# A graph layer on one core: normalizing the first gathered rows in place, and finishing the output inside the loop

## The edit

The first 16 gathers fetch rows of x itself, not of h, so they wait for no normalization; each of these four blocks is then normalized where it lies (`raw_statistics` on VectorE, `raw_normalize` on ScalarE). GpSimd takes no part in normalizing h, VectorE and ScalarE share its columns, and ScalarE clears `aggT`. The groups of the output are now 125 neighbouring rows (row c*125+p, before p*25+c). One group is finished in each unit of the loop, and the last one behind it. That needs every destination of the group to be aggregated by then, so late windows are counted with the misfits and lead to the slow path.

```diff
-NQ = NC // 5
+OWN_S, CHUNK_S, FINAL_S, STORE_S = 2, 4, 6, 7
-SHARES = [(5, 3, 1), (3, 4, 1), (4, 3, 1)]
+SHARES = [(5, 4), (4, 4), (4, 4)]
...
+            # sync
+            sp.dma_start(x_sb[0:112, :], x_rows[0:112, :]).then_inc(row_io, 16)
+            sp.dma_start(x_sb[112:NP, :], x_rows[112:NP, :]).then_inc(row_io, 16)
...
+            sp.wait_ge(fin_done, NC)
+            sp.dma_start(out[(NC - 1) * NP:NC * NP, :], fin_sb[:, :]).then_inc(row_io, 16)
...
             # gpsimd
-            pool.memset(aggT[:, :], 0.0).then_inc(agg_zero, 1)
...
+            gather(0, 0, HTILES, rows=x)
             pool.wait_ge(h_out, 32 * len(CHUNKS))
-            gather(0, 0, HTILES)
             gather(0, 1, HTILES - PEG[1])
...
             # scalar
+            a.copy(aggT[:, :], eps[0:D, 2:3].broadcast_to([D, AGGW])).then_inc(agg_zero, 1)
...
+            def raw_normalize(q):
+                tiles = slice(q * BLOCK, (q + 1) * BLOCK)
+                act.wait_ge(raw_var, q + 1)
+                a.activation(raw_stat[:, 5, tiles], raw_stat[:, 4, tiles], ACT.Sqrt, bias=eps[:, 0:1],
+                             scale=1.0 / D).then_inc(raw_std, 1)
+                act.wait_ge(raw_shift, q + 1)
+                for j in range(q * BLOCK, (q + 1) * BLOCK):
+                    last = a.activation(g_sb[0][:, j, :], g_sb[0][:, j, :], ACT.Relu, bias=raw_stat[:, 0, j:j + 1],
+                                        scale=raw_stat[:, 3, j:j + 1])
+                last.then_inc(raw_done, 1)
+            def own_copy(c):
+                act.wait_ge(l2_done, UNIT * c + FINAL_S)
+                a.copy(own_chunk[:, :], hT[:, bass.ds(c * NP, NP)]).then_inc(own_done, 1)
+            def store(c):
+                act.wait_ge(fin_done, c + 1)
+                act.dma_start(out[bass.ds(c * NP, NP), :], fin_sb[:, :]).then_inc(row_io, 16)
...
                 relu(u, s)
+                if known(u) and u == 0 and s < HALF:
+                    raw_normalize(s)
...
+                if s == OWN_S and not (known(u) and u == 0):
+                    own_copy(u - 1)
+                if s == STORE_S and not (known(u) and u == 0):
+                    store(u - 1)
...
             # tensor
-            def own(q):
-                for c in range(5):
-                    mm(ps_out[q][0:NP, c * D:(c + 1) * D], hT[:, 5 * q + c, :], ws_sb[:, :],
-                       start=(c == 0), stop=False)
+            def final(c):
+                pe.wait_ge(own_done, c + 1)
+                mm(ps_fin, own_chunk[:, :], ws_sb[:, :], start=True, stop=False)
+                pe.wait_ge(chunk_done, c + 1)
+                mm(ps_fin, agg_chunk[:, :], wn_sb[:, :], start=False, stop=True).then_inc(fin_ps, 1)
...
                     wait_count(pe, msg_done, b - 1)
+                    if s == FINAL_S - 1 and not (known(u) and u == 0):
+                        final(u - 1)
...
-            for q in range(NQ):
-                for c in range(5):
-                    last = mm(ps_out[q][0:NP, c * D:(c + 1) * D], aggT[:, 5 * q + c:N:NC], wn_sb[:, :],
-                              start=False, stop=(c == 4))
-                last.then_inc(out_ps, 1)
...
             # vector
+            def raw_statistics(q):
+                tiles = slice(q * BLOCK, (q + 1) * BLOCK)
+                dve.wait_ge(gathered[q], landed(0, q))
+                for j in range(q * BLOCK, (q + 1) * BLOCK):
+                    last = v.bn_stats(raw_stats[:, j, :], g_sb[0][:, j, :])
...
+            def message(u, s): # the lines it gains
+                if known(u) and b < HALF:
+                    dve.wait_ge(raw_done, b + 1)
+                if s == FINAL_S - 1 and not (known(u) and u == 0):
+                    finish(u - 1)
...
                 if before:
+                    if known(pu) and UNIT * pu + ps < HALF:
+                        raw_statistics(ps)
                     message(pu, ps)
...
+            def chunk(c):              # at the end of turn CHUNK_S
+                dve.wait_ge(agg_done, UNIT * c + UNIT + CHUNK_S - 1)
+                dve.wait_ge(l2_done, UNIT * c + FINAL_S)
+                v.tensor_copy(agg_chunk[:, :], aggT[:, bass.ds(c * NP, NP)]).then_inc(chunk_done, 1)
+            def finish(c):
+                dve.wait_ge(fin_ps, c + 1)
+                dve.wait_ge(row_io, 32 + 16 * c)
+                v.scalar_tensor_tensor(fin_sb[:, :], ps_fin, 0.0, x_sb[:, bass.ds(c, 1), :].rearrange("p c f -> p (c f)"),
+                                       ALU.max, ALU.add).then_inc(fin_done, 1)
```

More of the change, by code:

```diff
@@ L126, in gnn_layer @@
         outside = sb("outside", [P, 2])
+        lim_i = sb("lim_i", [1, LIMS * UNIT], i32)
+        lim = sb("lim", [1, LIMS * UNIT])
+        early = sb("early", [1, BLOCKS])
+        n_early = sb("n_early", [1, 1])
         misfits = sb("misfits", [1, 1], i32)
+        own_chunk = sb("own_chunk", [D + 2, NP])
+        agg_chunk = sb("agg_chunk", [D, NP])
+        fin_sb = sb("fin_sb", [NP, D])
         iota_i = sb("iota_i", [P, SWEEP], i32)
@@ L165, in gnn_layer @@
         x_in = [sem(f"x_in{q}") for q in range(len(CHUNKS))]
-        w_in, dst_in, h_out, stored = (sem(n) for n in ("w_in", "dst_in", "h_out", "stored"))
-        v_step, p_step = sem("v_step"), sem("p_step")
+        w_in, dst_in, h_out = (sem(n) for n in ("w_in", "dst_in", "h_out"))
+        v_step = sem("v_step")
         ones_set, iota_set, agg_zero, const_rows, idents = (
@@ L191, in gnn_layer @@
         peg_done, evac_done = sem("peg_done"), sem("evac_done")
-        out_ps, out_ready = sem("out_ps"), sem("out_ready")
+        row_io, early_done, early_sum = (sem(n) for n in ("row_io", "early_done", "early_sum"))
+        own_done, chunk_done, fin_ps, fin_done = (sem(n) for n in ("own_done", "chunk_done", "fin_ps", "fin_done"))
+        m_chunk, m_fin, m_out = (sem("m_" + n) for n in ("chunk", "fin", "out"))
         m_nat, m_idx, m_gather, m_t, m_copy, m_l1, m_relu, m_l2, m_msg, m_hot, m_scat, m_agg, m_dst, m_mask = (
@@ L259, in load_half @@
                     sp.nop(nofuse=True)
-                sp.dma_start(idx_sb[k][:, :], src[h]).then_inc(idx_in[k], 16)
+                if not (known(u) and h == 0):
+                    sp.dma_start(idx_sb[k][:, :], src[h]).then_inc(idx_in[k], 16)
             sp.dma_start(dst_sb[:, :], dst).then_inc(dst_in, 16)
@@ L267, in _ @@
             for q, (c0, c1) in enumerate(CHUNKS):
-                for part in (h_dve, h_act, h_pool):
+                for part in (h_dve, h_act):
                     sp.wait_ge(part, q + 1)
@@ L275, in _ @@
             load_half(UNITS, 0)
-            with sp.If(flag_on(sp) > 0):
+            flag = flag_on(sp)
+            sp.wait_ge(fin_done, NC)
+            sp.dma_start(out[(NC - 1) * NP:NC * NP, :], fin_sb[:, :]).then_inc(row_io, 16)
+            sp.wait_ge(row_io, 32 + 16 * NC)
+            with sp.If(flag > 0):
                 def load_tile(t):
@@ L286, in _ @@
                     load_tile(t)
-            for q in range(NQ):
-                sp.wait_ge(out_ready, q + 1)
-                sp.dma_start(out_v[:, 5 * q:5 * q + 5], h_sb[:, 5 * q:5 * q + 5]).then_inc(stored, 16)
-            sp.wait_ge(stored, 16 * NQ)
+                with sp.Fori(0, NC) as c:
+                    sp.wait_ge(m_out, c + 1)
+                    sp.dma_start(out[bass.ds(c * NP, NP), :], fin_sb[:, :]).then_inc(row_io, 16)
+                sp.wait_ge(row_io, 32 + 32 * NC)
         @block.gpsimd
@@ L298, in _, with gather @@
             pool.iota(iota_i[:, :], [[1, SWEEP]], base=0, channel_multiplier=0).then_inc(iota_set, 1)
-            pool.memset(aggT[:, :], 0.0).then_inc(agg_zero, 1)
-            def gather(u, k, tiles):
+            pool.iota(lim_i[:, :], [[NP, LIMS], [0, UNIT]], base=-NP, channel_multiplier=0).then_inc(iota_set, 1)
+            def gather(u, k, tiles, rows=h_dram):
                 pool.wait_ge(idx_in[k], 16 * u + 16)
@@ L306, in gather @@
                     pool.indirect_dma_start(
-                        g_sb[k][:, j, :], None, h_dram[:, :],
+                        g_sb[k][:, j, :], None, rows[:, :],
                         bass.IndirectOffsetOnAxis(ap=idx_sb[k][:, j:j + 1], axis=0)
                     ).then_inc(gathered[HALF * k + j // BLOCK], 16)
[L312 to L321, removed]
+            gather(0, 0, HTILES, rows=x)
             pool.wait_ge(h_out, 32 * len(CHUNKS))
-            gather(0, 0, HTILES)
             gather(0, 1, HTILES - PEG[1])
@@ L355, in _ @@
             act.wait_ge(shift_done, 1)
-            for (c0, c1), (dve_cols, act_cols, _) in zip(CHUNKS, SHARES):
+            for (c0, c1), (dve_cols, act_cols) in zip(CHUNKS, SHARES):
                 for c in range(c0 + dve_cols, c0 + dve_cols + act_cols):
@@ L391, in node_evacuate @@
                 n = min(4, NC - 4 * i)
-                a.copy(hT[0:D, 4 * i:4 * i + n, :],
+                a.copy(hT_v[:, 4 * i:4 * i + n, :],
                        ps_g[i % 2][0:D, 0:n * NP].rearrange("p (c n) -> p c n", c=n)).then_inc(node_sb, 1)
```

(69 more changed lines are left out.)

41 lines of the change are left out of this document (21 added, 20 removed).

## The computation

```python
h = maximum(layernorm(x), 0)                      # x: 3125 x 96, fp32
r = relu(edge_attr @ W1.T + b1)                   # 103125 edges, 17 attributes
w = r @ W2.T + b2
msg = w * h[src]
agg = segment_sum(msg, dst, num_segments=3125)    # dst is sorted
out = x + relu(h @ Ws.T + bs + agg @ Wn.T + bn)
```

## The kernel as it stood

| | |
|---|---|
| time, median of 3 runs | 886.69 us (886.64 to 889.01) |
| the profiled execution | 886.7 us, its span 884.8 us |
| busy: PE / PEld / DVE / ACT / POOL | 95% / 85% / 63% / 36% / 73% |
| PE by 40 slices, tenths | `0589999999999999999999999999999999999997` |
| granted TensorE clock, tenths | `9889999999999999999999999999999999999997` |
| chain that ended last | PE 91%, POOL 3%, issue 2%, DVE 1%, DMA 1% |

### Profiler output for the unedited kernel

One profiled execution on the slowest core, in us unless ns is written; L12 is line 12 of the kernel. 1 busy time (PEld: TensorE's weight loads), 2 busy tenths in 40 slices (PEclk: granted clock), 3 DMA queues, 4 the chain that ended last, 5 costly groups with the idle time before them and its releaser, 6 DMA issues.

```text
span 884.8 us, 24916 instructions
## 1 busy us (share of the span) xinstructions
PE 838.6 (95%) x8048; PEld 754.7 (85%) x8048; DVE 558.1 (63%) x2235; ACT 315.3 (36%) x530; POOL 645.7 (73%) x674
## 2 busy tenths in 40 slices
PE   0589999999999999999999999999999999999997
PEld 0478888889889898889889889888888888888897
DVE  6666666666666666566666666665666666666651
ACT  3624333333343333333334333333343343333330
POOL 4877777777777777777777777777777777777750
PEclk9889999999999999999999999999999999999997
DMA  5223232232222232232232222222322222322211
GB/s 158 48 54 72 53 67 58 55 69 55 54 70 55 54 71 53 55 69 55 54 70 53 55 69 55 60 64 53 67 58 53 68 56 53 71 53 55 55 33 55
DMA packets 44689, 53.90 MB, mean 61 GB/s; under 512 B 19851, under 2 KB 33254, under 8 KB 44676
## 3 DMA queue, kind: packets, MB, share of 16 engines
q0 software_dynamic: 21088, 32.43, 18.8%
q1 hardware_dynamic: 23588, 21.31, 7.8%
HBM read 51.29 MB, written 2.40 MB: 61 GB/s over the span
## 4 chain that ended last, share of the span: by engine, by line
PE 91%; POOL 3%; issue 2%; DVE 1%; DMA 1%; SPq 0%; DVEq 0%; ACT 0%; POOLq 0%
PE ps_g L519 52%; PE ps_l L492 17%; PE ps_ag L504 10%; PE ps_t L477 5%; PE ps_l L485 5%; POOL gathered L306 3%; PE ps_l L606 1%; DMA x_sb<-x_in 1%; PE ps_g L606 1%; DVE pick L707 1%; DMA h_rows<-h_sb 0%; PE ps_l L468 0%; POOL tmp_n L316 0%; PE ps_g L468 0%; POOL h_sb L320 0%
## 5 line engine op out<-in xcount | busy, mean ns | idle before, releaser
L306 POOL DMA_INDIRECT gathered<-h_rows,idx x659 | 637.3, 967 | 205.2 <-issue 194.4
L519 PE MATMUL ps_g<-h_part,pick 125*128 125x288 bf16 x3675 | 681.6, 286 | 8.0 <-DVE gathered L726 1.8
L519 PEld LDWEIGHTS ps_g<-h_part,pick 125*128 125x128 bf16 x3675 | 353.8, 115 | 42.8 <-DVE gathered L726 18.8
L718 DVE TENSOR_TENSOR msg<-ps_l,gathered 128x384 f32<-128x384 f32 x202 | 112.7, 558 | 293.3 <-PE ps_l L492 288.3
L492 PE MATMUL ps_l<-w_sb,relu 97*128 97x96 f32 x1616 | 287.7, 261 | 0.0
L492 PEld LDWEIGHTS ps_l<-w_sb,relu 97*128 97x128 f32 x1616 | 266.1, 191 | 21.7
L381 ACT COPY stackT<-ps_t 122x512 bf16<-122x512 bf16 x202 | 118.3, 586 | 438.8 <-PE ps_t L477 435.8
L707 DVE TENSOR_SCALAR pick<-srcx 125x384 bf16<-125x384 f16 x1250 | 261.2, 277 | 0.4
L504 PEld LDWEIGHTS ps_ag<-hot,msg 128*96 128x96 f32 x1616 | 228.9, 163 | 20.4 <-issue 0.5
L504 PE MATMUL ps_ag<-hot,msg 128*96 128x32 f32 x1616 | 223.1, 220 | 0.5 <-DVE aggT L746 0.5
L387 ACT ACTIVATE relu<-ps_l 96x512 f32<-96x512 f32 x202 | 120.6, 597 | 3.1 <-PE ps_l L485 3.1
(11 more groups left out here) (73 smaller groups left out, 121.6 us busy)
## 6 DMA issues: line engine op xcount, KB each, us to landing
gathered<-h_rows,idx POOLq DMA_INDIRECT x659, 2.5
srcb<-src_rows SPq DMA_DIRECT2D x50, 187.5 KB
nat<-attr_half SPq DMA_DIRECT2D x51, 136.0 KB
out_rows<-h_sb SPq DMA_DIRECT2D x5, 234.4 KB
idx<-src_half SPq DMA_DIRECT2D x51, 8.0 KB
x_sb<-x_in SPq DMA_DIRECT2D x2, 336.0 KB
h_rows<-h_sb SPq DMA_DIRECT2D x2, 336.0 KB
dst_sb<-dst_tiles SPq DMA_DIRECT2D x1, 408.0 KB, 5.2
```

The lines of the kernel that those rows point to most:

```text
L306: pool.indirect_dma_start(g_sb[k][:, j, :], None, h_dram[:, :], bass.IndirectOffsetOnAxis(ap=idx_sb[k][:, j:j + 1], axis=0)).then_inc(gath ...
L519: last = mm(ps[:, 0:NPARTS * D], pick[k][:, c, at * TILE:(at + 1) * TILE], h_part[:, c].rearrange("p n f -> p (n f)"), start=(c == 0), sto ...
L718: v.tensor_tensor(msg[s % 2][:, :, :], ps_l2[s % 2][:, 0:BLOCK * D].rearrange("p (j f) -> p j f", j=BLOCK), g_sb[k][:, q * BLOCK:(q + 1) * ...
```

## A guess before measuring

The prediction took TensorE, busy 95% of the span, to bound the loop. Start +8.5 us, and ends and loop together about -6.5 us (loop +10.5, tail about -17), summed to +2 us: 888.5 us, range 883 to 893.

## Timing with the edit

The edit cost 1.7% of the run time.

The changed kernel takes 901.57 us (median; 900.91 to 901.94) beside 887.04 us: ratio 1.0166, 95% interval 1.0147 to 1.0185. The forecast was 888.5 us, 883 to 893. The profiled execution has a span of 900.1 us, 15.3 us more than before.

What follows compares the result with a forecast made beforehand.

Steps and rivals of the forecast that it cites:

- its loop: In the loop, 24 units each gain two fp32 products of 96 columns, 10.5 us in all.
- The step that failed: In the loop, VectorE (63% busy) and ScalarE (36%) have room for a chunk copy, final sum and store per unit.
- The products' price: In the loop, four fp32 products of 96 columns take 0.87 us, so two cost 0.44 us a unit.
- The end: Behind the loop, aggregate records and own-row products leave the tail, which shortens by about 17 us.
- The 11.8 us of aggregate products: Behind the loop, the fifty aggregate records that leave the tail, 4.74 + 7.02 = 11.8 us.
- The start: Before the loop settles, chains ahead of the last h part and queued casts, less the gather wait and hiding: +8.5 us.
- The chain per block: At the start, statistics and normalizations ahead of each of four raw blocks' messages, about 4.2 us each.

## Afterwards

### Why the prediction was wrong

**Main cause.** The changed kernel is 14.5 us slower (15.3 us in the profiled executions) because its loop lost about 22 us, where the prediction gave it 10.5, and that outweighs, together with 10.6 us at the start, the 17.3 us won at the end. The forecast added up 8.5 + 10.5 - 17 = +2 us, the trace 10.6 + 22.0 - 17.3 = +15.3 us: of the 13.3 us between them 11.5 are the loop's. Most of the missing half of the loop's loss, 9.7 us, is VectorE's finishing operation, 0.26 us long, put between layer 2 and a reduction that TensorE waits for: TensorE waited 0.40 us in each of 24 units. With that operation alone moved to the end of the turn (its product term left out) the waits were gone and the kernel took 893.06 us, and with products and finish moved, and the same work, 890.79 us, not 901.57.

**The step that failed** is the sentence that VectorE at 63% and ScalarE at 36% have room for a chunk copy, a final sum and a store per unit. VectorE did have room, 2.24 us of idle time just ahead of that very operation. But it waited there for layer 2, and the two operations behind it, the message and the reduction of picked rows, run against TensorE's picks with no slack. A share of busy time says how much an engine can take, not where. The prediction should have asked what waits for the message of that turn. The kernel before had the answer, on VectorE's timeline and on the chain of waits:

```profile
850.43 0.45 DVE L726 TENSOR_REDUCE gathered<-ps_g 128x96 f32<-128x288 f32 x1
...
850.93 0.30 PE ps_g L519
```

The reduction ends at 850.88 us, and the pick that needs its bank begins at 850.93.

**The products' price held.** Four fp32 products in 0.87 us gave 0.44 us a unit. With one of the two left out, the kernel took 896.00 us, 5.6 us less, beside 24 x 0.22 = 5.3. They cost their time once wherever they stand, since they delay layer 2 and the later picks alike. With everything moved out of the way a unit took 33.41 us and in the kernel before 32.92: 0.49 us.

**The end held.** About 17 us were forecast, 17.3 measured: 18.8 us from the last scatter to the end became 4.8. The 11.8 us of aggregate products there were long because their columns were read with a stride of 25 elements: with neighbouring rows in the kernel before, 50 records took 5.47 us. For the first 20 strided ones it was not the clock: they took 0.237 us each at granted clocks of 1.00 and then 0.77. The 30 behind them took 0.234 us each, mostly at 0.50; how much of theirs is the stride is less clear, since the 20 contiguous own products that ran at a mean clock of 0.58, in the kernel with the new start alone, took 0.184 us each and not 0.112. In the loop the copy of a chunk makes them contiguous, which the prediction's price of 0.44 us had assumed and the runs bear out.

**The start was right in kind and 2 us too small.** Forecast +8.5 us; measured +9.0 us to the end of turn 4, and 1.6 us more in the next unit, where the granted clock fell. The chain per block was put at 4.2 us and measured 4.0, and the last h part began 8.9 us later. With the new start alone the kernel took 898.37 us, 11 us over the old, 7.1 of them lost by turn 5 of unit 1. With the new start's gathers and normalizations taken out of the changed kernel it took 894.17 us, and it still reached turn 5 of unit 1 2.1 us later than the kernel before. One chain of statistics for all four blocks gave back only 2.6 us (898.99 us), and writing the transposed h without a stride nothing by itself (901.64 us). With one chain ScalarE was busy for the whole of 36 to 48 us and TensorE at half its clock, so taking one cost away may only uncover the next. How the rest splits between these two was not separated. The prediction had no term for TensorE's clock in that stretch: the mean granted clock from 36 to 48 us was 0.61 in the kernel before and 0.50 in the changed one.

**The 1.6 us behind turn 4.** The table by stretches of the changed kernel (us, then busy time of PE, PEld, DVE, ACT, POOL, granted clock, DMA share, GB/s):

```profile
70.00:72.00 2.00, 1.89 (x18) 1.76 (x19) 1.97 (x10) 0.48 (x1) 1.39 (x3) 0.90 0.15 41
72.00:74.00 2.00, 2.00 (x11) 1.66 (x9) 0.00 (x0) 0.60 (x2) 1.70 (x2) 0.50 0.24 49
```

TensorE had waited 1.89 us for a reduction just before, and then did 11 matmul records in 2 us instead of some 20: 1.2 GHz, not 2.4. The kernel before had the same wait, 1.82 us, and kept a granted clock of 1.00. What decides between the two was not found: with products and finish moved the clock stayed at 1.00 there and this stretch was 1.3 us shorter, and with the finish alone moved it fell to 0.50 again. No finish has run yet at that point in any of them, so the fall is not the finish's doing; it is luck as far as the prediction goes.

**The best version.** With finish and products moved, seven pick columns in the second quarter of a half, the h parts made early and one chain of statistics, the kernel took 867.16 us, ratio 0.9781 (0.9760 to 0.9803). The finishing in the loop pays: 6 us together with the old start (881.73 us). The new start with one chain at least costs nothing: 867.16 us beside 868.60 us with the old start and the h parts made early too, with intervals that overlap. The quartering of the picks alone took the kernel before to 878.63 us.

### What to carry to other kernels

When work is moved into a loop bound by another engine, price it there twice: by its own duration on the bound engine, and on the others by what stands behind it in their queue. Find the operation whose result the bound engine takes with no slack, and put the new one behind it, even if its engine idles just ahead of it. A small operation at the wrong place costs its waits and addresses as well (0.42 us in the chain for 0.10 us of work), and a result that lands 0.05 us before it is used marks such a place. Before shortening products that run above a stream of stores, ask how long the stores take by themselves: here 50 product records went from 11.76 to 5.47 us, and what stands behind the last scatter still grew from 18.8 to 19.5 us.

### What the hardware showed that I had not expected

- Weights read with a stride were slow to load: 125 columns of fp32 at a pitch of 25 elements took 0.33 us a load, contiguous ones 0.19 us, and 50 product records took 11.76 and 5.47 us, the second at a granted clock of 1.00 throughout. Writing with a stride on ScalarE was slow as well: 0.57 us for 96x500 elements contiguous, 1.1 us with the stride. The Trainium skill, "Advanced Engine Details and Errata", section "Memory Cachelines", says that SBUF wants at least two hits on a 16-byte line to hide its latency; at a pitch of 100 bytes there is one, and the traces agree in direction.
- Stores whose pieces in DRAM are 384 bytes long moved 91 GB/s with the DMA engines busy for 0.38 of the time, and those with pieces of 1,920 bytes 100 GB/s at 0.31, for the same 1.2 MB. The Trainium skill, "DMA: Bandwidth & Descriptors", section "Specifications", gives 512 bytes as the least for full rate; these two runs agree in direction, with a loss of a tenth.
- TensorE's granted clock was 0.50 (1.2 GHz) from 36 to 48 us of the changed kernel, where TensorE was busy 9.25 of 12 us and waited for other engines in between. Eight layer-2 records took 1.86 us there, not 1.03. In the changed kernel ScalarE's normalizations still hold the third message; with one chain of statistics and the copies without a stride it is these products.
